# Norm statistics by full columns, a clip that reads PSUM, and a subtraction moved from GpSimd to VectorE

## The diff under test

In the convolution the statistics are taken a column at a time over all 256 channel pairs instead of in two halves: none in an image's first quarter of groups, one a group in the next two quarters, two a group in the last. The first image's statistics are written out without a loop. The loads run 30 instead of 26 chunks ahead. The clip is a `tensor_tensor` against a broadcast cell in PSUM instead of a `tensor_scalar`. The order of steps changes on DVE (`out_sb` last), ACT (`z` behind `z_relu`), POOL (`x_less_mean` ahead of `zc`, `x_lo` a step earlier) and PE (up columns ahead of down columns). In routing the `x_lo` subtraction goes from POOL to DVE, `list_taken` moves from the end of a list's first block to the start of its second, and the last list products start tile by tile.

```diff
-SPAN = 32
+SPAN = 64
+        limit = v_ps[:, 0, 2 * VW:2 * VW + 1]
-            AHEAD = LPI + 10
+            AHEAD = LPI + 14
...
+            dve.memset(limit, CLAMP).then_inc(s_zero, 1)
...
-            def part(n, k, u):
-                if u == 0:
-                    x_loaded(dve, n * G + k // SPAN * SPAN + (SPAN - 1))
-                for w in range(2):
-                    col = k % SPAN * 2 + w
-                    dve.bn_stats(parts[:, bass.ds(k // SPAN, 1), bass.ds(col, 1), :]...,
-                                 ring[:, bass.ds((n % 2) * PAIRS + (k // SPAN) * (SPAN * JG), SPAN * JG), bass.ds(col, 1)]...)
+            def part(n, col):
+                dve.bn_stats(parts[:, 0:1, bass.ds(col, 1), :]...,
+                             ring[:, bass.ds((n % 2) * PAIRS, PAIRS), bass.ds(col, 1)]...)
...
+            def columns(u, each, at):
+                n = state["n"] + 1
+                if u == 0:
+                    x_loaded(dve, n * G + G - 1)
+                for w in range(each):
+                    part(n, at - G // 4 if each == 1 else (at - 3 * G // 4) * 2 + G // 2 + w)
...
-                    dve.tensor_scalar(zk[:, o], zk[:, o], CLAMP, None, ALU.min).then_inc(s_clip, 1)
+                    if live(k - 5):
+                        dve.wait_ge(s_vh, k - 4)
+                    dve.tensor_tensor(zk[:, o], zk[:, o], limit.broadcast_to([P, 9 * UP]), ALU.min).then_inc(s_clip, 1)
...
-            with dve.Fori(0, G // 4) as i:
-                for u in range(4):
-                    part(0, i * 4 + u, u)
-            over_groups(dve, lead, boundary)
+            x_loaded(dve, G - 1)
+            for col in range(W):
+                part(0, col)
+            over_groups(dve, lead, boundary, ((1, 0), (3, 1), (4, 2)))
...
-                for lag, step, par in ((9, rows_down, o), (10, cols_down, s), (6, cols_up, s), (4, rows_up, u)):
+                for lag, step, par in ((9, rows_down, o), (6, cols_up, s), (10, cols_down, s), (4, rows_up, u)):
...
+            def x_lo(b, s):
+                dve.wait_ge(s_xh, b + 1)
+                dve.sem_inc(s_pass, 1)
+                dve.tensor_tensor(lo_part(s), xn[:], hi_part(s), ALU.subtract).then_inc(s_xl, 1)
...
-                past(0, 6)
+                past(0, 9)
+                if q == 1 and not (isinstance(b, int) and b < QB):
+                    list_taken(blk)
...
                 past(27, 32)
+                x_lo(b, s)
...
-                if q == 0 and not first:
-                    list_taken(blk)
...
-            def x_lo(b, s):
-                pool.wait_ge(s_xh, b + 1)
-                pool.tensor_tensor(lo_part(s), xn[:], hi_part(s), ALU.subtract).then_inc(s_xl, 1)
...
-            pe.wait_ge(s_fin, 1)
-            pe.wait_ge(s_fa, 1)
             for i in range(TB):
+                pe.wait_ge(s_fh, i + 1)
+                pe.wait_ge(s_fa, i + 1)
```

More of the change, by code:

```diff
@@ L130, in conv_phase, with over_groups, image @@
         LAG = 10
-        def over_groups(eng, lead, boundary):
+        def over_groups(eng, lead, boundary, quarters=((4, 0),)):
+            def image(n, first, more):
+                a = first
+                for end, each in quarters:
+                    b = end * G // 16
+                    with eng.Fori(n * G // 4 + a, n * G // 4 + b) as i:
+                        for u in range(4):
+                            lead(i * 4 + u, u, (each, i * 4 + u) if more and each else 0)
+                    a = b
             boundary(0)
             for k in range(FIRST):
-                lead(k, k % 4, NI > 1)
-            with eng.Fori(FIRST // 4, G // 4) as i:
-                for u in range(4):
-                    lead(i * 4 + u, u, NI > 1)
+                lead(k, k % 4, 0)
+            image(0, FIRST // 4, NI > 1)
             if NI > 2:
@@ L142, in over_groups @@
                     boundary(n)
-                    with eng.Fori(0, G // 4) as i:
-                        for u in range(4):
-                            lead(n * G + i * 4 + u, u, True)
+                    a = 0
+                    for end, each in quarters:
+                        b = end * G // 16
+                        with eng.Fori(a, b) as i:
+                            for u in range(4):
+                                lead(n * G + i * 4 + u, u, (each, i * 4 + u) if each else 0)
+                        a = b
             if NI > 1:
@@ L149, in over_groups @@
                     for u in range(4):
-                        lead(i * 4 + u, u, False)
+                        lead(i * 4 + u, u, 0)
             for k in range(NG, NG + LAG):
-                lead(k, k % 4, False)
+                lead(k, k % 4, 0)
         def live(k):
@@ L208, in _ @@
                     load(m, m % 2, False)
-            sp.wait_ge(s_zero, 4)
+            sp.wait_ge(s_zero, 5)
             for c in range(LOADS, max(pieces, default=0)):
@@ L241, in lead @@
             def lead(k, u, stats_too):
+                s, o = u % 2, 1 - u % 2
                 g, on = gated(k, 7)
-                s, o = u % 2, 1 - u % 2
                 if on:
@@ L248, in lead @@
                                        ZD[0][:, o].rearrange("p a b -> p (a b)"), ALU.subtract).then_inc(s_zl, 1)
[L249 to L252, removed]
                 st = stats[:, bass.ds(state["n"] % 2, 1)]
@@ L261, in lead @@
                                           ALU.subtract).then_inc(s_xc, 1)
+                g, on = gated(k, 7)
+                if on:
+                    pool.wait_ge(s_zl, g + 1)
+                    pool.tensor_tensor(ZC16[:, o], Z16[:, o, :, CG:CG + 1, MAIN:UP].broadcast_to([P, 2, CG, REM]),
+                                       corner_mask.rearrange("p (a c r) -> p a c r", a=1, r=REM)
+                                       .broadcast_to([P, 2, CG, REM]), ALU.mult).then_inc(s_zc, 1)
+                if s == 0:
+                    g, on = gated(k, 2)
+                    if on:
+                        pool.wait_ge(s_xh, g // 2 + 1)
+                        pool.tensor_tensor(XD[1][:, 1 - u // 2], xn[:, 1 - u // 2], XD[0][:, 1 - u // 2],
+                                          ALU.subtract).then_inc(s_xl, 1)
                 else:
@@ L270, in lead @@
                                           ALU.mult).then_inc(s_xn, 1)
[L271 to L275, removed]
             state = {}
@@ L283, in _ @@
                 act.dma_start(stage[:, at[k]:at[k] + shapes[k]], t).then_inc(s_const, 16)
-            act.wait_ge(s_zero, 4)
+            act.wait_ge(s_zero, 5)
             for r in (0, 32):
@@ L305, in lead @@
                     act.activation(WR[0][:, o], wr_ps[:, 0:(CG + 1) * H], ACT.Copy).then_inc(s_wh, 1)
[L306 to L311, removed]
                 g, on = gated(k, 6)
@@ L322, in lead @@
                     act.activation(ZT16[:, s], Z16[:, s, :, 0:CG, MAIN:UP], ACT.Copy).then_inc(s_zt, 1)
+                g, on = gated(k, 7)
+                if on:
+                    act.wait_ge(s_clip, g + 1)
+                    wait(act, s_wmm, g - 1)
+                    wait(act, s_zc, g - 1)
+                    act.activation(ZD[0][:, o].rearrange("p a b -> p (a b)"), zk[:, o], ACT.Copy).then_inc(s_zh, 1)
                 if s == 0:
@@ L334, in _ @@
             dve.memset(r_ps[:, 0:H], 0.0).then_inc(s_zero, 1)
+            dve.memset(limit, CLAMP).then_inc(s_zero, 1)
+            dve.wait_ge(s_zero, 5)
             scale = {"up_rows": 2.0, "up_cols": -2.0 * 2.0 ** 0.5, "down_main_neg": -1.0, "down_tail_cols": -1.0}
@@ L355, in _ @@
                 n += 3
-            def part(n, k, u):
-                if u == 0:
-                    x_loaded(dve, n * G + k // SPAN * SPAN + (SPAN - 1))
-                for w in range(2):
-                    col = k % SPAN * 2 + w
-                    dve.bn_stats(parts[:, bass.ds(k // SPAN, 1), bass.ds(col, 1), :].rearrange("p a w f -> p (a w f)"),
-                                 ring[:, bass.ds((n % 2) * PAIRS + (k // SPAN) * (SPAN * JG), SPAN * JG), bass.ds(col, 1)]
-                                 .rearrange("p j w -> p (j w)")).then_inc(s_part, 1)
+            def part(n, col):
+                dve.bn_stats(parts[:, 0:1, bass.ds(col, 1), :].rearrange("p a w f -> p (a w f)"),
+                             ring[:, bass.ds((n % 2) * PAIRS, PAIRS), bass.ds(col, 1)]
+                             .rearrange("p j w -> p (j w)")).then_inc(s_part, 1)
             def boundary(n):
@@ L410, in lead @@
                                       ALU.subtract).then_inc(s_vl, 1)
[L411 to L416, removed]
                 g, on = gated(k, 9)
@@ L422, in lead @@
                 if on and stats_too:
-                    part(state["n"] + 1, g % G, u)
+                    columns(u, *stats_too)
                 g, on = gated(k, 6)
@@ L431, in lead @@
                                                  op1=ALU.min).then_inc(s_zk, 1)
+                g, on = gated(k, 10)
+                if on:
+                    dve.wait_ge(s_omm, g + 1)
```

(51 more changed lines are left out.)

## What the kernel has to compute

```python
# x: [8, 512, 64, 64] float32
x = x + conv(_ln_c(x), bias, up_filter, down_filter)   # _ln_c: mean and variance over the 512 channels
t = _to_tokens(x)                                      # 32768 tokens of 512
t = t + _moe(_ln_t(t), gate_w, gate_b, w1, w3, w2)     # 64 experts, 8 a token, 1024 rows an expert
x = _from_tokens(t, x)

def conv(x, ...):                      # upsample by 2, bias, leaky, clip, downsample by 2
    y = _upfirdn2d_sep(x, up_filter, 2, 1, (11, 10, 11, 10), 4.0)
    y = y + bias[None, :, None, None]
    y = jnp.where(y >= 0, y, y * 0.2) * sqrt(2)
    y = jnp.clip(y, -256.0, 256.0)
    return _upfirdn2d_sep(y, down_filter, 1, 2, (0, 0, 0, 0), 1.0)
```

## The kernel as it stood

| what | value |
|---|---|
| median of 3 runs | 6035.41 us |
| the profiled execution | 6039.73 us, its span 6038.1 us |
| PE, PEld, DVE, ACT, POOL busy in the span | 5239.0, 3659.5, 4235.6, 3910.0, 4208.3 us |
| first `bn_stats` on DVE, first operation of POOL on an image | 25.2 us, 100.1 us |
| convolution, routing, experts (by the slices and windows) | to about 2850 us, to about 3680 us, to the end |
| POOL's wait for ACT at image boundaries (160 to 2800 us) | 53.3 us in 14 waits |
| PE's wait for POOL's x_lo, same stretch | 119.0 us in 241 waits |
| routing: ACT's wait for r_ve, DVE's for the list products, 2900 to 3700 us | 133.7 us in 27, 12.8 us in 6 |
| end of routing: the last 64 list products on PE | 9.81 us, after a wait of 18.91 us |

### Profiler output for the unedited kernel

How to read it: one execution, slowest core, us unless ns; L and a number is a source line. 1 busy time by engine, 2 the same in 40 slices (tenths; PEclk the granted TensorE clock), 3 DMA queues, 4 the chain that set the end, 5 groups by cost and what they waited for, 6 DMA issues and landing times. The chain is left out here.

```text
span 6038.1 us, 176184 instructions
## 1 busy us (share of the span) xinstructions
PE 5239.0 (87%) x61952; PEld 3659.5 (61%) x61953; DVE 4235.6 (70%) x8435; ACT 3910.0 (65%) x6112; POOL 4208.3 (70%) x3008
## 2 busy tenths in 40 slices
PE   2999999999999999998666564999999999999974
PEld 2777777777777777777555453444444444444444
DVE  6999999999999999887998993333333333333321
ACT  2888888888888888886888784444444444444421
POOL 2999999999999999997111112676666767666631
PEclk9999999999999999999777877999999999999986
DMA  6333333333333332222333236999999999999978
GB/s 138 108 95 111 102 99 101 100 101 100 101 100 101 107 95 91 75 77 89 129 124 116 109 124 128 220 212 217 218 211 221 208 220 217 213 221 209 219 160 321
DMA packets 1130404, 891.44 MB, mean 148 GB/s; under 512 B 848946, under 2 KB 915634, under 8 KB 1130292
## 3 DMA queue, kind: packets, MB, share of 16 engines
q1 hardware_dynamic: 1006368, 574.90, 34.5%
q0 software_dynamic: 122304, 314.64, 23.7%
q10 hardware_dynamic: 1620, 0.64, 0.1%
HBM read 382.47 MB, written 440.40 MB: 136 GB/s over the span
## 5 line engine op out<-in xcount | busy, mean ns | idle before, releaser
L247 POOL TENSOR_TENSOR z<-z_leaky,z 128x1242 f16<-128x1242 f32 x512 | 1265.1, 2471 | 68.6 <-ACT z L311 68.6
L1358 POOL DMA_INDIRECT tokens<-e_y,e_scatter_ids x512 | 798.1, 1559 | 501.1 <-ACT e_y L1404 384.0
L442 PE MATMUL z_ps<-c_up_cols_hi,v_hi 128*128 128x138 f16 (+1 forms) x5120 | 941.7, 229 | 0.0
L442 PE MATMUL z_ps<-c_up_cols_lo,v_hi 128*128 128x138 f16 (+1 forms) x5120 | 928.8, 224 | 0.0
L442 PE MATMUL z_ps<-c_up_cols_hi,v_lo 128*128 128x138 f16 (+1 forms) x5120 | 928.6, 224 | 0.0
L429 DVE SCALAR_TENSOR_TENSOR z_leaky<-z_ps,z_relu 128x828 f32<-128x828 f32 (+1 forms) x1024 | 771.6, 795 | 69.0 <-ACT z_relu L317 58.1
L1459 PE MATMUL e_h_ps<-e_xt_hi,e_w_hi 128*128 128x512 f16 x2048 | 776.9, 379 | 14.7 <-DMA e_xt_lo<-e_rows 14.7
L1459 PE MATMUL e_h_ps<-e_xt_lo,e_w_hi 128*128 128x512 f16 x2048 | 776.7, 379 | 0.0
L1459 PE MATMUL e_h_ps<-e_xt_hi,e_w_lo 128*128 128x512 f16 x2048 | 776.7, 379 | 0.0
L317 ACT ACTIVATE z_relu<-z_ps 128x828 f32<-128x828 f32 (+1 forms) x1024 | 682.3, 685 | 68.1 <-PE z_ps L442 59.3
L404 DVE TENSOR_SCALAR z_leaky<-z_leaky 128x1242 f32<-128x1242 f32 x512 | 704.6, 1376 | 17.4
(11 more groups left out here) (228 smaller groups left out, 15666.2 us busy)
## 6 DMA issues: line engine op xcount, KB each, us to landing
e_w_f<-w_dram SPq DMA_DIRECT2D x192, 512.0 KB, 5.4
normed_rows<-zeros SPq DMA_DIRECT2D x132, 576.0 KB, 4.8
tokens<-zeros SPq DMA_DIRECT2D x132, 512.0 KB, 4.7
x_ring<-x_dram SPq DMA_DIRECT2D x128, 512.0 KB, 4.1
out_dram<-out_sb SPq DMA_DIRECT2D x512, 128.0 KB, 2.0
normed_rows<-r_rows SPq DMA_DIRECT2D x28, 1152.0 KB, 4.4
r_xs<-out_dram SPq DMA_DIRECT2D x31, 1024.0 KB, 5.1
tokens<-r_xt SPq DMA_DIRECT2D x28, 1024.0 KB, 6.5
```

The costliest lines, as they stand in the source:

```text
L247: pool.tensor_tensor(ZD[1][:, o].rearrange("p a b -> p (a b)"), zk[:, o], ZD[0][:, o].rearrange("p a b -> p (a b)"), ALU.subtract).then_in ...
L442: return pe.matmul(dst, a, b, start=first, stop=False, skip_group_check=True)
L1358: pool.indirect_dma_start(xtok, bass.IndirectOffsetOnAxis(ap=scatter_ids[:, s, t:t + 1], axis=0), yb[:, s, t], None, compute_op=ALU.add).t ...
```

## Expected

The prediction took POOL and DVE, alike full, to bound the convolution, and routing to be a DVE and ACT cycle. Sum: 6035 - 20 - 64 - 9 - 8 + 33 = 5967 us, range 5925 to 6015 us in 8 of 10 cases.

## Measured

New time over old: 0.9771, so faster.

| | before | after |
|---|---|---|
| median | 6036.28 us (4 runs) | 5900.28 us (4 runs) |
| ratio | | 0.9771, 95% interval 0.9754 to 0.9788 |
| the profiled execution, its span | 6039.73, 6038.1 us | 5894.26, 5892.6 us |
| POOL's first operation on an image | 100.1 us | 79.9 us |
| first to last `z` step of POOL (512 groups; the convolution) | 2717.3 us | 2665.5 us |

Of the steps named here, `z` on ACT casts the clipped values to 16 bits, `z` on POOL takes the rest that the cast left, `zc` is POOL's small corner product behind it, and `r_sd` is a square root that ACT takes once in each routing block.

What follows compares the result with a forecast made beforehand.

Steps and rivals of the forecast that it cites:

- The step that failed: Convolution: POOL's work stays the same, so no large gain; outside each image's last quarter it stays within 5 us.
- Two statistics columns in a group: Convolution, last quarter of images: DVE needs about 0.3 us a group more than POOL allows, 112 groups, some 33 us lost.
- The pace before: Convolution of the kernel before: at about 120 image groups in the 640 us stretch, a group takes 5.33 us.
- The clip was put at 1.45 us: Convolution, DVE: the clip reading a PSUM operand takes 1.45 us instead of a mean of 1.38.
- The start was put at 20 us: First image's statistics: wait for the whole image, estimated at 44 us, then need 32 us; 20 us gained.
- Routing was to give 73 us: Routing, 28 blocks: 2.3 us a block, 64 us, plus 9 us from the list step.
- the list step: Routing: it no longer waits 2.1 us and fills part of the wait for the scores, 7 times: 9 us gained.
- A plain block: Routing: each of 28 blocks, a DVE and ACT cycle of about 26.5 us, gets 2.3 us shorter, 64 us.
- the moved subtraction: Routing: the 2048-element subtraction takes 2.2 us on DVE and no longer stalls three r_is_hi steps; 1.5 us a block gained.
- the other moved steps: Routing: three more r_is_hi steps fill the wait for the scores, 0.8 us a block gained.
- The last list products: End of the kernel: pipelining the last list tiles saves 8 us.
- The rival: Convolution: columns and clip make DVE the limit in every group, 5.6 us; loses 138 us, kernel 6072 us; slower given 0.06.

## Looking back

### Why the prediction was wrong

The direction was right, the size was not: a gain of 68 us to 5967 us was forecast, with 5925 as the lower end, and 136 us were gained, to 5900. By the profiled executions the convolution came out 85 us shorter than forecast, and everything else together 7 us longer.

**The step that failed** was "the same POOL work stays in the convolution, so there is no large gain there", with its sequel that three quarters of each image, those with none or one of the new statistics columns a group, would stay within 5 us of before. The convolution, from the first to the last group on GpSimd (POOL), became 52 us shorter, from 2717 to 2666 us. The list of GpSimd's instructions stays the same, but not the time of one: its corner product fell from 904 to 469 ns in each of the 512 groups, because VectorE's (DVE's) clip no longer shuts it out. The prediction read GpSimd's 615.6 busy us of 640 as work, and VectorE's 621.9 too. In each group 0.44 us of the one was waiting, and about 0.7 us of the other (the clip's mean of 1.38 us less its own 0.66). With the clip alone back in its old form the kernel took 6041 us instead of 5900. And with the cell that holds the clip's limit in SBUF instead of PSUM, the instruction otherwise the same, it took 6324 us. The trace of the kernel before had this in plain sight: the clip took 1.02 us in one group and 1.91 in another, each time ending 0.66 us after GpSimd's running operation, and an operation on 160 elements took 0.91 us. The prediction saw just this between the same two engines in routing, and priced it there, and did not ask where else such a pair stands.

**The main cause of the measured outcome** is that VectorE and GpSimd no longer block each other, in two places, in which lie about 90 of the 145 us between the two traces (52 in the convolution, 38 in routing). The earlier start gives 20, other moved steps in routing 23, and the end 12. In routing the blocking went with the subtraction that moved to VectorE: with it alone back on GpSimd the kernel took 5936 us, 35 more. In the convolution it went with the clip's operand in PSUM, but this pays only together with the new order of steps on ScalarE (ACT): the clip alone, put into the kernel before with the wait that it brings, made it slower, 6099 us against 6038, and ScalarE's old order alone, put back into the kernel after, made it 6020. With the freed GpSimd and ScalarE's old order, the clip, ScalarE's cast of its result, the relu behind that cast and VectorE's next group wait for each other in a ring that takes 5.3 us, where the blocked kernel took 5.22. With the cast behind the relu the ring is open. A group without statistics then takes 4.88 us, and now TensorE (PE) is the full engine, busy 246.6 of 250 us in the last image; in the other groups it is VectorE, with 5.07 us for one column and 5.50 for two. What the two runs lose (141 us with the clip put back, 120 us with the order) overlaps and must not be added.

**What was right.** Two statistics columns in a group were to make it 0.3 us longer than before; such a group takes 5.50 us against 5.22, some 31 us in 112 groups where 33 were forecast. (The pace before was put at 5.33 us; the starts lie 5.22 apart.) What was missed is that the groups with none or one column went to 4.89 and 5.07 us, and those of the last image to 4.88. The last image alone gives 22 of the convolution's 52 us, the seven before it about 4 each. The clip was put at 1.45 us and takes 1.44. The start was put at 20 us and gave 20: the whole image was estimated to be there at 44 us and 64 columns to take 32, and the columns ran from 44.0 to 75.2 us. But that start is all that the full columns bring: with the statistics by halves again the kernel took 5897 us, the same as with columns, since the 20 us of the start are paid back with 15 us in the convolution.

**Small terms.** Routing was to give 73 us (64 from the blocks, 9 from the list step) and gave 61. A plain block was put 2.3 us shorter and is 2.4, 24.2 instead of 26.6 us; the split was less good, 1.5 us forecast for the moved subtraction and 1.8 measured by putting it back, 0.8 for the other moved steps and 0.6 left for them. The blocks that take the list went from 30.8 to 27.5 us, but the block before each of them gave only 1.1 to 1.3 us (31.6 and 30.4 to 30.5 and 29.1), so 28 times 2.3 us was too much. The last list products were to give 8 us, and from ScalarE's last square root of routing to the last of them it is 39.9 and 31.9 us, so they gave 8. Another 4 us of the 12 behind that square root lie further on, in code that the change leaves alone; kernels that share all the code behind that square root differ there by up to 5 us (2380.2 to 2385.5 us), so the 4 us may be scatter.

**The rival**, 6072 us with VectorE as the limit of every group, came in part: VectorE does set the pace in the groups with columns, but at 5.07 and 5.50 us and not at the 5.6 us in all groups that 6072 us would take. The danger was real all the same. Any one of three single edits, the clip's limit in SBUF, ScalarE's old order, or the clip in its old form, brings the convolution above 2790 us.

### What to carry to other kernels

When two engines each look full, ask of the durations whether they are work: a small operation that takes twice what its size wants, or one instruction with two alternating durations that ends at a fixed distance behind another engine's, is waiting inside its own bar. Such blocking found in one stage is to be looked for in every stage that runs the same two engines. And when a block goes, trace the next ring of waits before counting the gain: here the same clip that is worth 141 us in the new order made the kernel 60 us slower in the old one, and one step put back in its old place on a third engine costs 120 us.

### What the runs showed of the hardware

- The clip as a `tensor_scalar` in float32 from SBUF to SBUF on DVE and POOL's `tensor_tensor` steps exclude each other for the whole instruction: the clip ends 0.66 us after the running `z`, and `zc` 0.32 us after the clip. The waiting hides in the waiter's recorded duration (the clip 1.02 or 1.91 us, `zc` 0.91 instead of 0.47) and is no idle time in the waits. The clip's own part is 0.66 us for 1242 elements, so it is the faster form, and the kernel with the slower one (1.44 us) wins.
- A `tensor_tensor` with both operands in SBUF does the same for 1.30 us, even where one operand is a single broadcast cell (`zc` 1.56 us); with that cell in PSUM `zc` takes 0.47 us.
- A `bn_stats` over 256 elements that lie 256 bytes apart is recorded at 607 ns where 128 take 371: (607 - 371) / 128 = 1.84 ns an element, against the 1.05 ns of the z_leaky steps (1012 and 577 ns for 828 and 414 elements).
